# A mixture-of-experts FFN at the end of a cross-attention kernel: eight dense experts with split bf16 rows, and two slots per token with masked fp32 rows

## The chip, the cores and the metric

The kernel runs on one core of one Trainium2 chip. The time is device microseconds (us) of the whole program. A core has five engines that run side by side and wait for each other by semaphores: PE (TensorE, matrix products into PSUM; its weight loads have a row of their own, PEld), DVE (VectorE), ACT (ScalarE), POOL (GpSimd) and SP (SyncE, which here only issues DMAs).

## The reference

1024 tokens of width 128 attend to 6404 context rows (16 heads of width 8); what matters here is the FFN behind it, with F = 512, E = 8 experts, R = 16 low-rank rows for each expert, and the K = 2 best experts of each token:

```
t       = rmsnorm(x) * norm_w                          # 1024 x 128
probs   = softmax(t @ gate_w.T)                        # 8 experts
topw, topi = top_k(probs, 2);  topw /= sum(topw)       # the weight is 0 for the other six experts
h1[e]   = t @ w1.T + 2 * (t @ a1[e].T) @ b1[e].T
h3[e]   = t @ w3.T + 2 * (t @ a3[e].T) @ b3[e].T
act[e]  = silu(h1[e]) * h3[e]                          # 1024 x 512
out_e   = act[e] @ w2.T + 2 * (act[e] @ a2[e].T) @ b2[e].T
x      += sum over e of weight[e] * out_e
```

All inputs and the output are fp32.

## The kernel before, in words

**Attention.** Sixteen heads follow each other. For each head DVE takes row maxima (`max_unit`, L868) of the next head's scores, PE makes scores (L1190) and products with V (L1203), ACT the exponentials (L716). The order of PE's work inside a head is written out by hand in `head` (L1243): a list `stream` of small jobs is spread over the 50 slots of the head by `some`. For the last head there is no next head, so its stream holds other jobs: `left_transposes`, the fourteen blocks of `PREP` (one every third place), and from place 59 on the eight `y_products`. Each `prep` block (L1085) writes one PSUM bank, DVE takes it out (`prep_evac`, L926), and the next block waits for that (`prep_ready`). Blocks 3, 4, 5, 0, 1, 2 are transposes of the FFN's weights. Blocks 6 to 13 (L1104 to L1108) make, for each expert, the product of a2 and b2 out of four fp32 matmuls on a copy of b2 that POOL has masked to the expert's rows (`masked`, L578); DVE scales it (L939) and POOL adds w2 (`w2e`, L587), so that the expert's down-projection is one dense 512 x 128 matrix.

Behind its last `prep_evac` DVE adds up the stored attention sums (`y_sum`, L946 and L947), for which the first `y_products` (L1226) waits.

**Between attention and FFN.** After the last head: softmax division and residual (L955 to L958), statistics, normalisation (L783), eight transposes (L1304), and ACT writes `t_t` with `norm_w` (L733, two halves of 512 tokens, `tt_ready`). This stretch is a chain.

**Low-rank rows as bf16 parts.** PE makes `t @ a1.T` and `t @ a3.T` for all 128 rows of (expert, r) (L1312); ACT and DVE split each into three bf16 parts (L738, L968, L741, L971), SP stores them to DRAM (L438) and loads them back for each expert (L445), so that eight pairs of parts stand on 128 partitions. The factors b1 and b3 are split by POOL (L581 to L584) and go the same way (L427, L431) under the last head. A product of `up` is then one bf16 matmul for 512 columns. Meanwhile PE makes the logits (L1316) and the sixteen dense products `base` (L1326, fp32, 512 columns each), ACT takes them out (L748), and DVE works out the softmax, the two choices (`choice`, L990 to L999) and the weights (L1000 to L1005).

**The FFN's loop.** A unit u is one expert and one half of the tokens, so there are sixteen units with four chunks of F each. For each chunk: `up` on PE (L1340, two bf16 matmuls into `SC`, two banks each, in turn), DVE adds `base` (L1026), ACT takes silu in place (L751), POOL multiplies into `act_t` (L595). `down(u, q)` (L1352) makes four fp32 matmuls for each of four groups of 128 tokens; PE's order is one `up`, then one `down` quarter that lies `DOWN_LAG` = 6 chunks back. `combine(u)` on DVE (L1013) multiplies by the expert's weight and adds to `x_sb`. After the last one SP stores the output (L449).

`SC` has two buffers, `uv_t` three (`HR`), `act_t` two, the down bank two; each is guarded by a semaphore (`uv_ready`, `act_ready`, `down_ps`, `down_used`).

Of the kernel before, what the change touches and what calls it, by code (L numbers as in the profile page):

```python
# [24 lines left out]
def xattn_ffn(nc, x, ctx_in, q_w, q_b, k_w, k_b, v_w, v_b, ln_g, ln_b, tln_g, tln_b,  # L25
              norm_w, w1, w3, w2, gate_w, a1, b1, a3, b3, a2, b2, out):
    fp32 = mybir.dt.float32
    bf16 = mybir.dt.bfloat16
# [76 lines left out]
    la_parts = nc.dram_tensor("la_parts", (2, 3, E * R, T), bf16, kind="Internal").ap()  # L105
    lb_parts = nc.dram_tensor("lb_parts", (2, 3, E * R, F), bf16, kind="Internal").ap()
# [4 lines left out]
    with ctx:  # L111
# [6 lines left out]
        def sem(name):  # L118
# [27 lines left out]
        lb = space1[:, 0:E * F].bitcast(bf16).rearrange("p (m e f) -> p m e f", m=2, e=E)  # L146
        b_split = space1[:, E * F:E * F + 3 * F].bitcast(bf16).rearrange("p (j n) -> p j n", j=3)
        b_res = space1[:, E * F + 3 * F:E * F + 5 * F]
        w2e = space1[:, 2 * E * F:3 * E * F].rearrange("p (e f) -> p e f", e=E)
# [4 lines left out]
        la_split = [space2[:, 1536 * i:1536 * (i + 1)].bitcast(bf16).rearrange("p (s n) -> p s n", s=3)  # L154
                    for i in range(2)]

        base = [w.rearrange("p (c m t) -> p c m t", c=FC, m=2)
                for w in (space1[:, E * F:2 * E * F], space2[:, 3 * T:3 * T + E * F])]
# [29 lines left out]
        expert_mask = sb("expert_mask", [128, E])  # L188
# [16 lines left out]
        masked = space2[:, 4608:4608 + E * D].rearrange("p (e d) -> p e d", e=E)  # L205
# [10 lines left out]
        la_res = [op1_w[:, T:2 * T], op1_w[:, 0:T]]  # L216
        uv_t = op0_w[:, 0:HR * T].rearrange("p (i m t) -> p i m t", i=HR, m=2)
        v_flat = v_all[:, :, :].rearrange("p j d -> p (j d)")
        la = [w.bitcast(bf16).rearrange("p (m t) -> p m t", m=2)
              for w in [v_flat[:, e * T:(e + 1) * T] for e in range(E - 2)] +  # L220
              [v_head[i][:, :, :].rearrange("p j w -> p (j w)")[:, 0:T] for i in range(2)]]
# [30 lines left out]
        la_loaded = [sem(f"la_loaded{e}") for e in range(E)]  # L252
# [26 lines left out]
        def _(sp):  # L279
# [148 lines left out]
            sp.wait_ge(S["b_stored"], 6 * 16)  # L428
            for m in range(2):
                for k, (_, j) in enumerate(TERMS):  # L430
                    sp.dma_start(lb[k * R:(k + 1) * R, m, :, :],  # L431
                                 lb_parts[m, j].rearrange("(e r) f -> r e f", r=R)).then_inc(S["b_loaded"], 16)


            for i, part in enumerate(("la_hi", "la_mid", "la_ready")):
                for m in range(2):
                    sp.wait_ge(S[part], m + 1)
                    sp.dma_start(la_parts[m, i], la_split[m][:, i, :]).then_inc(S["la_stored"], 16)  # L438
            sp.wait_ge(S["la_stored"], 6 * 16)
# [14 lines left out]
        def _(pool):  # L454
# [41 lines left out]
            block_mask(expert_mask, R)  # L496
# [79 lines left out]
            pool.wait_ge(S["prep_ready"], 3)  # L576
            for e in range(E):
                g.tensor_scalar(masked[:, e, :], b2_t[:, :], expert_mask[:, e:e + 1], None,  # L578
                                ALU.mult).then_inc(S["masked_ready"], 1)
            bt = b_t[:, :, :].rearrange("p m f -> p (m f)")  # L580
            step(g.tensor_copy(b_split[:, 0, :], bt))  # L581
            step(g.tensor_tensor(b_res, bt, b_split[:, 0, :], ALU.subtract))
            step(g.tensor_copy(b_split[:, 1, :], b_res))
            g.tensor_tensor(b_split[:, 2, :], b_res, b_split[:, 1, :], ALU.subtract).then_inc(S["bt_split"], 1)  # L584
            for e in range(E):
                pool.wait_ge(S["prep_ready"], 6 + e + 1)
# [13 lines left out]
        def _(act):  # L600
# [135 lines left out]
            for m in range(2):  # L736
                act.wait_ge(S["la_ps"], m + 1)
                s.activation(la_split[m][:, 0, :], SC[:, 1 - m, :], ACT.Copy).then_inc(S["la_hi"], 1)  # L738
            for m in range(2):
                act.wait_ge(S["la_res_done"], m + 1)  # L740
                s.activation(la_split[m][:, 1, :], la_res[m], ACT.Copy).then_inc(S["la_mid"], 1)  # L741
            act.wait_ge(S["lg_sub"], 1)
            s.activation(gt[:, 1, :, :], gt[:, 0, :, :], ACT.Exp).then_inc(S["lg_exp"], 1)
            act.wait_ge(S["b_stored"], 6 * 16)
            for n_b in range(4 * FC):
                hf, c, m = n_b // (2 * FC), n_b // 2 % FC, n_b % 2
                act.wait_ge(S["base_ps"], n_b + 1)
                s.activation(base[hf][:, c, m, :], SCB[:, n_b % 4, :], ACT.Copy).then_inc(S["base_ready"], 1)  # L748
            for n_h in range(2 * E * FC):
                act.wait_ge(S["uv_ready"], n_h + 1)  # L750
                s.activation(uv_t[:, n_h % HR, 0, :], uv_t[:, n_h % HR, 0, :], ACT.Silu).then_inc(S["silu_ready"], 1)  # L751
# [3 lines left out]
        def _(dve):  # L755
# [170 lines left out]
            def prep_evac(i, k):  # L926
# [39 lines left out]
            for m in range(2):  # L966
                dve.wait_ge(S["la_hi"], m + 1)
                v.tensor_tensor(la_res[m], SC[:, 1 - m, :], la_split[m][:, 0, :], ALU.subtract).then_inc(S["la_res_done"], 1)  # L968
            for m in range(2):
                dve.wait_ge(S["la_mid"], m + 1)  # L970
                v.tensor_tensor(la_split[m][:, 2, :], la_res[m], la_split[m][:, 1, :], ALU.subtract).then_inc(S["la_ready"], 1)  # L971


# [6 lines left out]
            lg = MX[:, 2, 0:TA * E].rearrange("p (a e) -> p a e", e=E)  # L980
# [9 lines left out]
            for top in range(2):  # L990
# [6 lines left out]
                link(v.tensor_tensor(choice, choice, over_e(gs[:, 5, :]), ALU.is_equal))  # L997
                if top == 0:
# [3 lines left out]
            for top in range(2):  # L1002
                link(v.tensor_tensor(gs[:, 3 + top, :], gs[:, 3 + top, :], gs[:, 6, :], ALU.mult))
                link(v.tensor_tensor(gt[:, 3 + top, :, :], gt[:, 3 + top, :, :], over_e(gs[:, 3 + top, :]), ALU.mult))
            link(v.tensor_tensor(gt[:, 5, :, :], gt[:, 3, :, :], gt[:, 4, :, :], ALU.add))  # L1005

            def combine(u):

                e, hf = u // 2, u % 2
                dve.wait_ge(S["down_ps"], u + 1)  # L1010
                for q in range(4):
                    a = hf * 4 + q
                    ins = v.scalar_tensor_tensor(x_sb[:, a, :], MX[:, u % 2, q * 128:(q + 1) * 128],  # L1013
                                                 gt[:, 5, a, e:e + 1], x_sb[:, a, :], ALU.mult, ALU.add)
# [3 lines left out]
            for u in range(2 * E):  # L1018
                for c in range(FC):
                    n_h = u * FC + c  # L1020
                    dve.wait_ge(S["h_ps"], n_h + 1)
                    if n_h >= HR:
                        dve.wait_ge(S["act_ready"], n_h - HR + 1)
                    if n_h == 0:
                        dve.wait_ge(S["base_ready"], 4 * FC)
                    v.tensor_tensor(uv_t[:, n_h % HR, :, :].rearrange("p m t -> p (m t)"), SC[:, n_h % 2, :],  # L1026
                                    base[u % 2][:, c, :, :].rearrange("p m t -> p (m t)"),
                                    ALU.add).then_inc(S["uv_ready"], 1)
                    if c == 2 and u >= 2:
# [7 lines left out]
        def _(pe):  # L1037
# [47 lines left out]
            def prep(i, k):  # L1085
# [17 lines left out]
                else:  # L1103
                    e = k - 6  # L1104
# [280 lines left out]
```

## Time and profile before

| | us |
|---|---|
| median of 3 runs (lowest to highest) | 1220.48 (1220.01 to 1222.26) |
| the profiled execution's own time | 1211.17 |
| its span, first to last instruction | 1209.4 |
| PE busy in the span | 1114.4 |
| DVE busy | 1075.4 |
| ACT busy | 975.0 |
| POOL busy | 179.8 |

A profile is one execution; the busy time of PE holds waiting inside its pipeline too, so a busy PE is not a PE at its peak. A clock of 1.00 in a row is PE's full 2.4 GHz, 0.50 is 1.2 GHz. In a timeline's row the numbers are start, length, engine, line, operation, output and input, and how many in a row; in brackets stands the idle time before it and what ended that. An fp32 matmul of the program stands as two instructions of PE, a bf16 matmul as one.

### The profile page before, as it was taken

To read this page: it belongs to the slowest core of one execution; us is meant where nothing else is said; L and a number is where in the kernel's file an instruction comes from. 1 tells how busy PE (TensorE), PEld (TensorE's weight loads), DVE (VectorE), ACT (ScalarE), POOL (GpSimd) and SP (SyncE) were. 2 spreads that over 40 slices of the span, in tenths; PEclk is the share of its full clock that TensorE was granted. 3 is DMA by queue.
4 is the path that set the end of the run, shared out by engine and by line. 5 is a ranking of instruction groups with operands and counts; after the bars stand their busy time and mean duration, and the time that the engine had idled before them with its cause. 6 is when DMAs were issued, how large, how long until landed. Compare 5 with 4: busy or idle time off the path is not lost.

```text
span 1209.4 us, 26500 instructions
## 1 busy us (share of the span) xinstructions
PE 1114.4 (92%) x10744; PEld 415.2 (34%) x10756; DVE 1075.4 (89%) x1199; ACT 975.0 (81%) x1785; POOL 179.8 (15%) x242
## 2 busy tenths in 40 slices
PE   3775899999999999999999999999999999978997
PEld 1432232323232323232222323232323225443776
DVE  7868999999999999999999999999999942136997
ACT  3541699999999999999999999999999996646442
POOL 4771000000000000000000000000000006103886
PEclk8887799999999999999999999999999999978999
DMA  6333005010101111010101010101010004202100
GB/s 179 89 93 90 17 17 102 18 44 17 48 24 48 28 33 36 25 39 22 44 16 45 17 44 17 44 17 44 17 52 23 18 4 97 37 9 96 68 21 18
DMA packets 49338, 51.92 MB, mean 43 GB/s; under 512 B 24044, under 2 KB 38886, under 8 KB 49088
## 3 DMA queue, kind: packets, MB, share of 16 engines
q1 hardware_dynamic: 47911, 49.75, 16.1%
q8 instruction: 84, 1.38, 0.5%
q10 hardware_dynamic: 1304, 0.48, 0.3%
q14 instruction: 39, 0.31, 0.1%
HBM read 39.00 MB, written 10.81 MB: 41 GB/s over the span
## 4 chain that ended last, share of the span: by engine, by line
DVE 69%; PE 14%; POOL 6%; issue 3%; ACT 3%; SPq 3%; DMA 1%; ACTq 1%; POOLq 0%; DVEq 0%
DVE space L868 63%; PE AC L1203 5%; POOL probs L595 3%; PE PS L1190 3%; DVE k_op L1026 3%; ACT probs L716 2%; PE PS L1125 1%; POOL space L524 1%; SPq L311 1%; SPq L323 1%; PE PS L1107 1%; DVE x_sb L1013 1%; PE PS L1352 1%; DMA v_all<-la_parts 1%; POOL space L533 1%
## 5 line engine op out<-in xcount | busy, mean ns | idle before, releaser
L868 DVE TENSOR_REDUCE space<-PS 128x2 f32<-128x984 f32 (+1 forms) x832 | 914.7, 1177 | 19.9 <-PE PS L1125 19.6
L716 ACT ACTIVATE probs<-PS 128x512 f32<-128x512 f32 x1600 | 865.0, 596 | 62.8 <-PE PS L1190 51.7
L1203 PE MATMUL AC<-probs,v_head 128*32 128x256 f32 x6400 | 508.0, 391 | 2.0 <-ACT probs L716 0.6
L1125 PE MATMUL PS<-k_op,q_max 64*128 64x492 bf16 (+1 forms) x1664 | 320.7, 379 | 38.0 <-DVE space L868 24.1
L1190 PE MATMUL PS<-q_exp,k_op 64*128 64x512 bf16 x1600 | 323.3, 388 | 9.5 <-ACT probs L716 9.4
L1203 PEld LDWEIGHTS AC<-probs,v_head 128*32 128x32 f32 x6400 | 127.7, 108 | 253.9 <-issue 139.6
L1190 PEld LDWEIGHTS PS<-q_exp,k_op 64*128 64x128 bf16 x1600 | 80.6, 93 | 341.3 <-ACT probs L716 315.8
L1125 PEld LDWEIGHTS PS<-k_op,q_max 64*128 64x128 bf16 x1664 | 95.1, 109 | 98.0 <-DVE space L868 53.4
L555 POOL TENSOR_TENSOR mparts_all<-negmax,zero 128x8 bf16<-128x8 f32 x16 | 3.2, 202 | 651.0 <-DVE negmax L877 651.0
L595 POOL TENSOR_TENSOR probs<-k_op 128x512 f32<-128x512 f32 x64 | 79.7, 1278 | 88.5 <-ACT k_op L751 88.2
L1026 DVE TENSOR_TENSOR k_op<-PS,space 128x1024 f32<-128x1024 f32 x64 | 74.4, 1217 | 12.7 <-PE PS L1340 9.4
L751 ACT ACTIVATE k_op<-k_op 128x512 f32<-128x512 f32 x64 | 40.4, 631 | 54.0 <-DVE k_op L1026 54.0
L1352 PE MATMUL PS<-space,probs 128*128 128x128 f32 x512 | 68.2, 278 | 3.1 <-POOL probs L595 2.0
L1352 PEld LDWEIGHTS PS<-space,probs 128*128 128x128 f32 x512 | 65.2, 191 | 16.5 <-POOL probs L595 10.2
L514 POOL COPY v_head<-v_all 128x400 f32<-128x400 f32 x16 | 8.3, 518 | 212.9 <-PE AC L1203 189.2
L955 DVE RECIPROCAL rden<-PS 128x48 f32<-128x48 f32 (+1 forms) x3 | 1.3, 424 | 36.7 <-PE PS L1240 36.7
L1340 PE MATMUL PS<-v_all,space 128*128 128x512 bf16 x87 | 29.0, 411 | 4.9 <-DMA v_all<-la_parts 2.4
L1071 PE MATMUL PS<-space,kw_sb 128*128 128x512 f32 (+1 forms) x26 | 17.5, 763 | 5.5 <-ACT space L637 5.4
L1013 DVE SCALAR_TENSOR_TENSOR x_sb<-PS,k_op,x_sb 128x128 f32<-128x128 f32 x64 | 17.9, 340 | 4.8 <-PE PS L1352 4.8
L672 ACT ACTIVATE v_all<-AC 128x512 f32<-128x512 f32 (+1 forms) x13 | 7.4, 569 | 15.6 <-PE AC L1081 15.6
L933 DVE TENSOR_SCALAR b_t<-PS 128x512 f32<-128x512 f32 x2 | 1.4, 691 | 20.6 <-PE PS L1097 20.6
L637 ACT ACTIVATE space<-PS,cols 96x512 f32<-96x512 f32 (+1 forms) x13 | 9.8, 756 | 11.4 <-PE AC L1081 11.4
(184 smaller groups left out, 407.7 us busy)
## 6 DMA issues: line engine op xcount, KB each, us to landing
k_op<-k_parts SPq DMA_DIRECT2D x30, 312.0 KB
k_op<-k_parts SPq DMA_DIRECT2D x30, 192.0 KB
k_parts<-space SPq DMA_DIRECT2D x36, 128.0 KB, 2.3
k_op<-k_parts SPq DMA_DIRECT2D x30, 96.0 KB
v_all<-la_parts SPq DMA_DIRECT2D x24, 96.0 KB
space<-lb_parts SPq DMA_DIRECT2D x16, 128.0 KB, 5.7
q_parts<-space SPq DMA_DIRECT2D x7, 256.0 KB, 3.1
q_max<-q_parts SPq DMA_DIRECT2D x32, 56.0 KB
```

The lines of the kernel that those rows point to most:

```text
L595: g.tensor_tensor(act_t[:, u % 2, c, :], uv_t[:, n_h % HR, 0, :], uv_t[:, n_h % HR, 1, :], ALU.mult).then_inc(S["act_ready"], 1)
L716: s.activation(probs[:, j % PR, hf * HALF:(hf + 1) * HALF], ST[:, st_bank(h, j, hf), :], ACT.Exp).then_inc(exp_done, 1)
L751: s.activation(uv_t[:, n_h % HR, 0, :], uv_t[:, n_h % HR, 0, :], ACT.Silu).then_inc(S["silu_ready"], 1)
L868: v.tensor_reduce(blockmax_v[par][:, c, kb, :], MU[:, u % 2 * 2:u % 2 * 2 + 2, 0:w], axis=AX.X, op=ALU.max).then_inc(mx_done, 1)
L1013: ins = v.scalar_tensor_tensor(x_sb[:, a, :], MX[:, u % 2, q * 128:(q + 1) * 128], gt[:, 5, a, e:e + 1], x_sb[:, a, :], ALU.mult, ALU.add)
L1026: v.tensor_tensor(uv_t[:, n_h % HR, :, :].rearrange("p m t -> p (m t)"), SC[:, n_h % 2, :], base[u % 2][:, c, :, :].rearrange("p m t -> p ...
L1071: p.matmul(SCB[:, 1 + gi % 2, 0:w], kw_sb[:, :], kn_t[:, gi % KNR, 0:w], start=True, stop=True).then_inc(S["k_ps"], 1)
L1125: ins = p.matmul(MU[:, u % 2 * 2 + g, 0:w], q_max[par][rows, :].rearrange("r (p c) -> r c p", c=TA // 2)[:, c, :], k_op[par][rows, n0:n0 + ...
L1190: p.matmul(ST[:, st_bank(h, j, hf), :], k_op[par][rows, j * 128:(j + 1) * 128], q_exp[par][rows, :], start=True, stop=True).then_inc(st_do ...
L1203: ins = p.matmul(AC[32 * q:32 * q + VW, c0:c1], v_head[par][:, j, :], probs[:, j % PR, hf * HALF + c0:hf * HALF + c1], start=(k == 0 and p ...
L1340: ins = p.matmul(SC[:, n_h % 2, m * HALF:(m + 1) * HALF], lb[:, m, e, c * 128:(c + 1) * 128], la[e][:, m, hf * HALF:(hf + 1) * HALF], star ...
L1352: ins = p.matmul(MX[:, u % 2, q * 128:(q + 1) * 128], act_t[:, u % 2, c, q * 128:(q + 1) * 128], w2e[:, e, c * 128:(c + 1) * 128], start=( ...
```

## The change

A unit is now one slot (first or second choice of each token) and one half of the tokens: four units in place of sixteen. What an expert's own low-rank rows were is now one set of 128 rows, (expert, r), in which all rows but those of the token's chosen expert are zero.

- Removed: blocks 7 to 13 of `PREP`, `masked`, `w2e`, the split of b1 and b3 and of the low-rank rows with all their DMAs (L424 to L445), the mask `expert_mask`, the sums L1004 and L1005.
- `prep` block 6 transposes a2 (`a2_t`); b2 is scaled by 2 as it is taken out.
- Logits come first after `t_t`, into the bank `AC`. Then for each half: eight `base_products`, two `low_rank` (fp32, 512 columns), two `slot_columns` (four fp32 matmuls of 128 x 128 with the identity, which turn the choices that POOL has spread over r (`spread`) into a mask with (expert, r) on partitions). ACT takes each of these banks out (`aux_evac`).
- DVE multiplies low-rank rows and mask (`slot_rows`, four 128 x 512 products for each half). The second half's are placed behind the first chunk's addition (`if i == 0: slot_rows(1)`).
- `up` is two fp32 matmuls of 512 columns. `um_products` (new) is four fp32 matmuls of 512 columns for each unit, `act @ a2`; DVE masks the result (`um_rows`); `down` has w2 itself and a fifth matmul, of `um_t` and b2. `combine` takes the weight of the slot.
- The loop has 16 chunks in place of 64; `um_products` stands at the first of the four places of `down`, then two quarters, one, one. `DOWN_LAG` is 5.

```diff
-    PREP = [3, 4, 5, 0, 1, 2] + list(range(6, 6 + E))
-    TERMS = [(i, j) for i in range(3) for j in range(3)][:128 // R]
-    DOWN_LAG = FC + 2
+    PREP = [3, 4, 5, 0, 1, 2, 6]
+    SLOTS = 2
+    DOWN_LAG = FC + 1
...
-            sp.wait_ge(S["bt_split"], 1)
-            for m in range(2):
-                for j in range(3):
-                    sp.dma_start(lb_parts[m, j], b_split[:, j, m * F:(m + 1) * F]).then_inc(S["b_stored"], 16)
...
-                        sp.dma_start(la[e][ks[0] * R:(ks[-1] + 1) * R, m, :], src).then_inc(la_loaded[e], 16)
...
-            for e in range(E):
-                g.tensor_scalar(masked[:, e, :], b2_t[:, :], expert_mask[:, e:e + 1], None,
-                                ALU.mult).then_inc(S["masked_ready"], 1)
...
-                g.tensor_tensor(w2e[:, e, :], w2e[:, e, :], w_t[:, 2, :], ALU.add).then_inc(S["prep_sum"], 1)
-            for n_h in range(2 * E * FC):
+            def spread(hf, sl):
+                pool.wait_ge(S["choice_ready"], sl + 1)
+                a = slice(hf * 4, hf * 4 + 4)
+                g.tensor_copy(choice_x[:, sl, a, :, :], gt[:, 3 + sl, a, :].unsqueeze(3).to_broadcast([128, 4, E, R])
+                              ).then_inc(S["spread_ready"], 1)
+            for hf in range(2):
+                for sl in range(SLOTS):
+                    spread(hf, sl)
+            for n_h in range(2 * SLOTS * FC):
...
+            for hf in range(2):
+                half = slice(hf * HALF, (hf + 1) * HALF)
+                for n_b in range(hf * 2 * FC, (hf + 1) * 2 * FC):
+                    base_evac(n_b)
+                for m in range(2):
+                    aux_evac(4 * hf + m, la_sb[:, m, half])
+                for sl in range(SLOTS):
+                    aux_evac(4 * hf + 2 + sl, slot_t[:, sl, half])
...
-            for m in range(2):
-                dve.wait_ge(S["la_hi"], m + 1)
-                v.tensor_tensor(la_res[m], SC[:, 1 - m, :], la_split[m][:, 0, :], ALU.subtract).then_inc(S["la_res_done"], 1)
...
+            def slot_rows(hf):
+                half = slice(hf * HALF, (hf + 1) * HALF)
+                for sl in range(SLOTS):
+                    dve.wait_ge(S["aux_ready"], 4 * hf + 3 + sl)
+                    for m in range(2):
+                        ins = v.tensor_tensor(la_slot[:, sl, m, half], la_sb[:, m, half], slot_t[:, sl, half], ALU.mult)
+                    ins.then_inc(S["slot_ready"], 1)
+            def um_rows(u):
+                hf, sl = u // SLOTS, u % SLOTS
+                dve.wait_ge(S["um_ps"], u + 1)
+                if u >= 2:
+                    dve.wait_ge(S["down_ps"], u - 1)
+                v.tensor_tensor(um_t[:, u % 2, :], MX[:, 2, :], slot_t[:, sl, hf * HALF:(hf + 1) * HALF],
+                                ALU.mult).then_inc(S["um_ready"], 1)
...
+            slot_rows(0)
+            for i in range(NU * FC + DOWN_LAG + 4):
+                if i < NU * FC:
...
+                    v.tensor_tensor(uv_t[:, i % HR, :, :].rearrange("p m t -> p (m t)"), SC[:, i % 2, :],
+                                    base[hf][:, c, :, :].rearrange("p m t -> p (m t)"),
+                                    ALU.add).then_inc(S["uv_ready"], 1)
+                if i == 0:
+                    slot_rows(1)
+                u, step_ = (i - DOWN_LAG) // 4, (i - DOWN_LAG) % 4
+                if step_ == 0 and 0 <= u < NU:
+                    um_rows(u)
+                if step_ == 3 and 0 <= u < NU:
+                    combine(u)
...
-                    for c in range(FC):
-                        ins = p.matmul(bank[:, c * 128:(c + 1) * 128], a2_nat[:, c * 128:(c + 1) * 128],
-                                       masked[:, e, :], start=True, stop=True)
+                    for c in range(FC):
+                        ins = p.transpose(bank[:, c * 128:(c + 1) * 128], a2_nat[:, c * 128:(c + 1) * 128], ident[:, :])
...
+            for hf in range(2):
+                for n_b in range(hf * 2 * FC, (hf + 1) * 2 * FC):
+                    base_products(n_b)
+                for m in range(2):
+                    low_rank(hf, m)
+                for sl in range(SLOTS):
+                    slot_columns(hf, sl)
...
                 for m in range(2):
-                    ins = p.matmul(SC[:, n_h % 2, m * HALF:(m + 1) * HALF], lb[:, m, e, c * 128:(c + 1) * 128],
-                                   la[e][:, m, hf * HALF:(hf + 1) * HALF], start=True, stop=True)
+                    ins = p.matmul(SC[:, n_h % 2, m * HALF:(m + 1) * HALF], b_t[:, m, c * 128:(c + 1) * 128],
+                                   la_slot[:, sl, m, hf * HALF:(hf + 1) * HALF], start=True, stop=True)
...
+            def um_products(u):
+                pe.wait_ge(S["act_ready"], (u + 1) * FC)
...
+                for c in range(FC):
+                    ins = p.matmul(MX[:, 2, :], a2_t[:, c, :], act_t[:, u % 2, c, :], start=(c == 0), stop=(c == FC - 1))
+                ins.then_inc(S["um_ps"], 1)
             def down(u, q):
                 if q == 0:
-                    pe.wait_ge(S["act_ready"], (u + 1) * FC)
+                    pe.wait_ge(S["um_ready"], u + 1)
...
-            for i in range(2 * E * FC + DOWN_LAG):
-                if i < 2 * E * FC:
+            for i in range(NU * FC + DOWN_LAG):
+                if i < NU * FC:
                     up(i // FC, i % FC)
-                if i >= DOWN_LAG:
-                    down((i - DOWN_LAG) // 4, (i - DOWN_LAG) % 4)
+                u, step_ = (i - DOWN_LAG) // 4, (i - DOWN_LAG) % 4
+                if i >= DOWN_LAG and step_ == 0:
+                    um_products(u)
+                elif i >= DOWN_LAG:
+                    for q in ((0, 1), (2,), (3,))[step_ - 1]:
+                        down(u, q)
```

## Rows read from the trace of the kernel before

**Rows 1.** A stretch: us, busy (x count) of PE, PEld, DVE, ACT, POOL; clock; DMA share; GB/s.

```profile
1120.00:1140.00 20.00, 19.29 (x136) 15.65 (x137) 19.14 (x30) 8.20 (x13) 17.22 (x15) 1.00 0.19 67
```

**Rows 2.** Timeline: two quarters of `down` on PEld; the last four on PE.

```profile
1114.85 1.08 PEld L1352 LDWEIGHTS PS<-space,probs 128*128 128x128 f32 x8
...
1116.17 1.08 PEld L1352 LDWEIGHTS PS<-space,probs 128*128 128x128 f32 x8
...
1201.20 3.84 PE L1352 MATMUL PS<-space,probs 128*128 128x128 f32 x32 [1.59 <-POOL probs L595]
```

**Rows 3.** Groups by form, 1106 to 1205 us: busy, mean ns, idle before and releaser.

```profile
L595 POOL TENSOR_TENSOR probs<-k_op 128x512 f32<-128x512 f32 x64 | 79.7, 1278 | 88.5 <-ACT k_op L751 88.2 <-PE PS L1352 0.4
L1026 DVE TENSOR_TENSOR k_op<-PS,space 128x1024 f32<-128x1024 f32 x64 | 74.4, 1217 | 12.7 <-PE PS L1340 9.4 <-POOL probs L595 2.8 <-DVE x_sb L1013 0.2
...
L751 ACT ACTIVATE k_op<-k_op 128x512 f32<-128x512 f32 x64 | 40.4, 631 | 54.0 <-DVE k_op L1026 54.0
```

**Rows 4.** Groups: PE's expert blocks; then ACT's exponentials at 1010 to 1031, 1050 to 1066 us.

```profile
L1107 PE MATMUL PS<-space,a_nat 128*128 128x128 f32 x64 | 9.3, 288 | 0.0
...
L716 ACT ACTIVATE probs<-PS 128x512 f32<-128x512 f32 x26 | 13.8, 599 | 7.9 <-PE PS L1190 7.9
...
L716 ACT ACTIVATE probs<-PS 128x512 f32<-128x512 f32 x30 | 15.5, 602 | 1.3 <-PE PS L1190 0.8
```

**Rows 5.** Timeline of ACT in the last head: gap at a transposing block, at an expert block.

```profile
1005.25 1.08 ACT L716 ACTIVATE probs<-PS 128x512 f32<-128x512 f32 x2 [0.44 <-PE PS L1190]
...
1013.81 1.09 ACT L716 ACTIVATE probs<-PS 128x512 f32<-128x512 f32 x2 [0.99 <-PE PS L1190]
```

**Rows 6.** Timeline: POOL's last two sums, DVE's second attention sum, the first `y_products`.

```profile
1027.71 1.27 POOL L587 TENSOR_TENSOR space<-space,w_t 128x512 f32<-128x512 f32 x1 [0.71 <-DVE space L939]
1030.77 2.18 POOL L587 TENSOR_TENSOR space<-space,w_t 128x512 f32<-128x512 f32 x1 [1.78 <-DVE space L939]
...
1031.73 2.29 DVE L947 TENSOR_TENSOR space<-space 15x1024 f32<-15x1024 f32 x1
...
1034.18 0.34 PE L1226 MATMUL PS<-k_op,q_max 8*128 8x432 bf16 x1 [1.27 <-DVE space L947]
```

**Rows 7.** Timeline: narrow fp32 products at the low clock, low-rank rows, logits.

```profile
1069.45 0.55 PEld L1238 LDWEIGHTS PS<-sum_sel,sums 128*128 128x128 f32 x2
1069.88 0.55 PEld L1240 LDWEIGHTS PS<-sum_sel,sums 128*128 128x128 f32 x2
...
1081.67 5.42 PE L1312 MATMUL PS<-probs,a_t 128*128 128x512 f32 x8
...
1086.92 1.85 PE L1316 MATMUL PS<-gate_t,probs 128*128 128x8 f32 x16
```

**Rows 8.** Timeline: ACT behind two base products; DVE's first logits step, second choice's end.

```profile
1097.57 0.60 ACT L748 ACTIVATE space<-PS 128x512 f32<-128x512 f32 x1 [0.26 <-PE PS L1326]
1098.43 0.60 ACT L748 ACTIVATE space<-PS 128x512 f32<-128x512 f32 x1 [0.26 <-PE PS L1326]
...
1091.67 0.22 DVE L978 TENSOR_REDUCE gs<-PS 128x8 f32<-128x64 f32 x1
...
1095.79 0.22 DVE L997 TENSOR_TENSOR k_op<-k_op,gs 128x64 f32<-128x64 f32 x1
```

**Rows 9.** Timeline: the first `up`; a DVE sum of 384 columns from SBUF.

```profile
1105.91 1.49 PE L1340 MATMUL PS<-v_all,space 128*128 128x512 bf16 x3 [2.38 <-DMA v_all<-la_parts]
...
1073.41 0.56 DVE L958 TENSOR_TENSOR x_sb<-x_sb,k_op 128x384 f32<-128x384 f32 x1
```

**Rows 10.** Stretches as in rows 1: PE's clock as it falls and rises.

```profile
1084.00:1085.00 1.00, 1.00 (x2) 0.34 (x1) 0.00 (x0) 0.00 (x0) 0.00 (x0) 0.50 0.00 0
...
1105.50:1106.00 0.50, 0.09 (x1) 0.21 (x3) 0.00 (x0) 0.00 (x0) 0.00 (x0) 0.68 0.19 74
...
1112.50:1113.00 0.50, 0.37 (x2) 0.11 (x2) 0.50 (x2) 0.40 (x1) 0.50 (x1) 0.99 0.18 70
...
1201.00:1202.00 1.00, 0.80 (x7) 0.80 (x8) 0.00 (x0) 0.00 (x0) 0.15 (x1) 1.00 0.00 0
```

More of the change, by code:

```diff
@@ L145, in xattn_ffn @@
         q_t = space1[:, NT * L + KNR * MB:NT * L + KNR * MB + T]
[L146 to L149, printed above, removed]
+        base = [space1[:, i * FC * T:(i + 1) * FC * T].rearrange("p (c m t) -> p c m t", c=FC, m=2)
+                for i in range(2)]
+        la_slot = space1[:, 2 * FC * T:2 * FC * T + 4 * T].rearrange("p (s m t) -> p s m t", s=SLOTS, m=2)
         space2 = sb("space2", [128, 7680])
@@ L153, in xattn_ffn @@
         y_den = space2[0:H - 1, 2 * T:4 * T].rearrange("p (i t) -> p i t", i=2)
[L154 to L158, printed above, removed]
+        la_sb = space2[:, 0:2 * T].rearrange("p (m t) -> p m t", m=2)
+        slot_t = space2[:, 2 * T:4 * T].rearrange("p (s t) -> p s t", s=SLOTS)
+        um_t = space2[:, 4 * T:4 * T + 2 * HALF].rearrange("p (i t) -> p i t", i=2)
         k_split = [space2[:, 1536 * i:1536 * (i + 1)].bitcast(bf16).rearrange("p (s n) -> p s n", s=3)
@@ L215, in xattn_ffn @@
         zt = op1_w[:, 0:T].rearrange("p (a d) -> p a d", a=TA)
-        la_res = [op1_w[:, T:2 * T], op1_w[:, 0:T]]
         uv_t = op0_w[:, 0:HR * T].rearrange("p (i m t) -> p i m t", i=HR, m=2)
         v_flat = v_all[:, :, :].rearrange("p j d -> p (j d)")
-        la = [w.bitcast(bf16).rearrange("p (m t) -> p m t", m=2)
-              for w in [v_flat[:, e * T:(e + 1) * T] for e in range(E - 2)] +
-              [v_head[i][:, :, :].rearrange("p j w -> p (j w)")[:, 0:T] for i in range(2)]]
+        choice_x = v_flat[:, 0:2 * TA * E * R].rearrange("p (s a e r) -> p s a e r", s=SLOTS, a=TA, e=E)
         gt = op1_w[:, T + 2 * HALF:T + 2 * HALF + 8 * TA * E].rearrange("p (i a e) -> p i a e", i=8, a=TA)
@@ L1306, in _, with base_products @@
                     ins.then_inc(S["tt_ps"], 1)
-            for m in range(2):
-                for hf in range(2):
-                    if m == 0:
-                        pe.wait_ge(S["tt_ready"], hf + 1)
-                    ins = p.matmul(SC[:, 1 - m, hf * HALF:(hf + 1) * HALF], a_t[:, m, :],
-                                   t_t[:, hf * HALF:(hf + 1) * HALF], start=True, stop=True)
-                ins.then_inc(S["la_ps"], 1)
             for a in range(TA):
-                ins = p.matmul(MX[:, 2, a * E:(a + 1) * E], t_t[:, a * 128:(a + 1) * 128], gate_t[:, :],
+                if a % 4 == 0:
+                    pe.wait_ge(S["tt_ready"], a // 4 + 1)
+                ins = p.matmul(AC[:, a * E:(a + 1) * E], t_t[:, a * 128:(a + 1) * 128], gate_t[:, :],
                                start=True, stop=True)
             ins.then_inc(S["lg_ps"], 1)
-            pe.wait_ge(S["la_res_done"], 2)
-            for n_b in range(4 * FC):
+            def base_products(n_b):
                 hf, c, m = n_b // (2 * FC), n_b // 2 % FC, n_b % 2
@@ L1325, in _, with aux_free, low_rank, slot_columns @@
                     pe.wait_ge(S["base_ready"], n_b - 3)
-                p.matmul(SCB[:, n_b % 4, :], w_t[:, m, c * 128:(c + 1) * 128],
+                p.matmul(SCB[:, (n_b + 2) % 4, :], w_t[:, m, c * 128:(c + 1) * 128],
                          t_t[:, hf * HALF:(hf + 1) * HALF], start=True, stop=True).then_inc(S["base_ps"], 1)
+            def aux_free(i):
+                if i >= 3:
+                    pe.wait_ge(S["aux_ready"], i - 2)
+            def low_rank(hf, m):
+                i = 4 * hf + m
+                aux_free(i)
+                p.matmul(MX[:, i % 3, :], a_t[:, m, :], t_t[:, hf * HALF:(hf + 1) * HALF],
+                         start=True, stop=True).then_inc(S["aux_ps"], 1)
+            def slot_columns(hf, sl):
+                i = 4 * hf + 2 + sl
+                aux_free(i)
+                pe.wait_ge(S["spread_ready"], 2 * hf + sl + 1)
+                for q in range(4):
+                    ins = p.matmul(MX[:, i % 3, q * 128:(q + 1) * 128],
+                                   choice_x[:, sl, hf * 4 + q, :, :].rearrange("p e r -> p (e r)"), ident[:, :],
+                                   start=True, stop=True)
+                ins.then_inc(S["aux_ps"], 1)
+            for hf in range(2):
[5 more added lines that the diff above has]
+                    slot_columns(hf, sl)
             pe.wait_ge(S["base_ready"], 4 * FC)
-            pe.wait_ge(S["b_loaded"], 16 * 2 * len(TERMS))
             def up(u, c):
-                e, hf = u // 2, u % 2
+                hf, sl = u // SLOTS, u % SLOTS
                 n_h = u * FC + c
```

106 lines of the change are left out of this document (33 added, 73 removed).

## The prediction

> **What bounds the kernel now.** I read the stretches first, then the timeline of the last 200 us, then single groups. Up to the last head nothing is touched, so the question is what the FFN and the last head are worth. In the FFN's loop [rows 1] PE and DVE are both busy 19 us of 20, and the work of every engine goes with the number of units, sixteen. The loop starts at 1105.91 with a wait for a DMA, the expert's copies of the split rows [rows 9], and PE ends at 1201.20 + 3.84 = 1205.04 [rows 2]. So 99.1 us lie between. In the last head PE spends 9.3 us on the expert blocks [rows 4]. The reader is to see what that does to ACT: beside them its 26 exponentials have 7.9 us of idle time, later 30 of them have 1.3; each gap ends with PE.
>
> **The last head.** Seven of the eight expert blocks go and the eighth becomes a transposing block. An expert block costs ACT 0.89 to 0.99 us, a transposing one 0.44 [rows 5]; the eight gaps add up to 7.5, so 7.5 - 0.4 = 7.1 us are saved. Without such blocks the exponentials run at ACT's own pace [rows 4], so what is late next is ACT itself. DVE's evacuations then end seven blocks earlier, and the addition of the attention sums behind them no longer holds the first `y_products`: 1.3 us more [rows 6]. Sum: -8.4; bounds -6 (a fifth of the gaps stays) and -9. POOL's masks and sums and SP's transfers there were not awaited any more; they are worth nothing. Between 1034 and 1081 us the chain is the same.
>
> **From `t_t` to the loop.** PE goes on at 1081.67 as before [rows 7]. Now the logits come first, sixteen instructions at the low clock. A pair of narrow ones takes 1069.88 - 1069.45 = 0.43 us there [rows 7], so 8 x 0.43 = 3.4 (at the full clock 1.85). Then 16 base products and 4 low-rank ones. ACT's evacuations start every 0.86 us because PE delivers one every 0.86 [rows 8]: 20 x 0.86 = 17.2. The slot columns are 16 fp32 matmuls of 128 columns; 16 such in the last quarters took 3.84 us [rows 2], 0.24 each: 3.8. The clock: the eight low-rank instructions took 5.42 us where 8 x 0.43 = 3.4 is their price at 2.4 GHz; they began at 0.50 [rows 7, 10]. The same 2.0 us now fall on the first base products (bounds 0, if the clock rises during the logits, and 3.4, if they run as long at 1.2 GHz as the loop did before, 7 us [rows 10]). Start of the loop: 1081.67 + 3.4 + 17.2 + 3.8 + 2.0 = 1108.1, or 2.2 later than before. So the split rows' whole detour through DRAM is paid for by the fp32 products and masks in its place: no gain here. The choices are no bound: DVE needs 1096.0 - 1091.7 = 4.3 us to the second choice [rows 8], POOL four copies of 512 columns, each priced at its 1.28 us for a product of that width at most [rows 3], while PE has 12 us of work before the first mask.
>
> **The loop.** PE's work: 32 `up` and 16 `um` products of 512 columns, 48 x 0.86 = 41.2; `down` has 4 x 4 x 5 = 80 small ones, 80 x 0.24 = 19.2 (lower bound from the period of a quarter, 1116.17 - 1114.85 = 1.32 less two bf16 products, each a quarter of 0.86: 0.89 / 4 = 0.22). DVE has 16 x 1.22 [rows 3], four masks and four `combine`, about 27 us in all, so PE alone is the bound; ACT (0.63) and POOL (1.28) for each chunk fit into PE's 3 us.
>
> Stalls of PE. At the start `slot_rows(1)`, four products of 512 columns from SBUF, stands between the first and second addition. 384 columns take 0.56 [rows 9], so 0.69 each and 2.8 together. PE has two buffers: `up` 0 to 2 run until 5.2 us after the start, the second addition ends at 1.7 + 0.2 + 1.2 + 2.8 + 1.2 = 7.1, so `up` 3 waits 2.0 us. Beside it falls POOL's first product. In rows 6, POOL's last sum, 1.27 us otherwise, took 2.18 beside DVE's attention sums from SBUF, and DVE's second sum of 1024 columns took 2.29 where an addition from PSUM of that length takes 1.22 [rows 3]. So one POOL product may hold DVE for its 1.28 us: the stall is 2.0 to 3.2, and I take 3.2. The Trainium skill, SBUF — State Buffer, section Who interferes with whom, says that a DVE instruction with two SBUF inputs and a GpSimd instruction that reads SBUF exclude each other; by that rule the stall would be 3.2, without it 2.0, and the trace above agrees with the rule. Later units hide this: `up` of one unit lies under `um` and `down` of the unit before. At the end nothing covers the last chunk: 0.2 + 1.2 (DVE) + 0.7 (ACT) + 1.4 (POOL) = 3.5 behind the last `up`, of which two quarters (2 x 5 x 0.24) cover 2.4, so 1.1; then `um_rows` between `um` and `down`, 0.7 + 0.2 = 0.9. Together 2.0.
>
> The clock again: before the loop PE stood 2.38 us [rows 9], the clock fell to 0.50 and was back 7 us later [rows 10]; 1.59 us before the last quarters [rows 2] left it at 1.00 [rows 10]. The stall of 2.0 to 3.2 us lies on both sides of that. I take that it falls, and price it at 5 us at half rate, 2.5 us lost (bounds 0 and 3.4).
>
> Loop: 41.2 + 19.2 + 3.2 + 2.0 + 2.5 = 68.1, so PE ends at 1176.2 in the old head's time, against 1205.04: -28.8. The last `combine` and the store are the same. **Sum: -28.8 - 8.4 = -37.2.** On the profiled execution's own time, 1211.17, this is 1174; that execution was 9.3 us under the median of the runs shown, 1220.48, and I subtract from the median: 1183.3 us.
>
> **The rivals.** (a) No fall of the clock and no exclusion of POOL and DVE: -2.5 - 1.2, 1179.6. For it speaks the 1.59 us that did no harm; against it rows 6. (b) The small fp32 products are bound by their weight loads and both stalls lie at their upper ends. Eight loads took 1.08 [rows 2], 0.27 for a matmul: 96 x 0.03 = 2.9, and 0.9 for the clock: 1187.1. Against it, 0.24 was measured with nothing else on PE. (c) The last head gives nothing back, as what looked like PE's gaps would be ACT's anyway: 1183.3 + 8.4 = 1191.7. Against it stand the 30 exponentials with hardly a gap [rows 4]. (d) **Slower than before:** the clock stays at 0.50 from the logits to the end, as it did through the narrow products of rows 7. Then PE's 17.2 + 3.8 + 41.2 + 19.2 = 81.4 us take as long again, less the 4.5 counted: 1260. It decides once 37.2 + 4.5 = 41.7 us of this work, half of it, run at half rate. Against it the loop before, mixed with the same fp32 products, had 1.00 throughout [rows 1]. That the change does not do what it says I give no chance of its own: the loop has a fourth of the chunks by its bounds.
>
> **How the numbers follow.** Forecast 0.45, (a) 0.25, (b) 0.15, (c) 0.08, (d) 0.03, the rest, mixtures of them, 0.04. The likeliest gives 1183.3. The range takes in (a) with its lower bounds (a clock that rises during the logits, 2.0, and 0.22 for the small products, 1.9) at about 1176 and (c) at 1192; (d) is left out. About 0.2% is what a measurement of this kernel can tell from no change. All cases but (d) are far beyond it: faster 0.96, slower 0.03, within 0.2% 0.01.
>
> **What the profile would show.** Right: no L1107-like blocks and ACT without gaps of 0.9 us in the last head; the sixteen base products with a first one or two of twice the length; the loop starting 2 us later behind the last head's end than before, with no wait for a DMA; `up` and `um` at 0.86 each; one idle stretch of PE of 2 to 3 us behind the third `up`, that ends with DVE, and a clock of 0.50 behind it; PE busy otherwise up to two short waits near the end; a loop of 65 to 70 us. Wrong: PE waiting for DVE or POOL in every unit, a clock of 0.50 for more than some 7 us in the loop, masks that arrive late from POOL, or a last head no shorter than before.

## The result and the profile after

| | before | after |
|---|---|---|
| median of the timed executions, us | 1220.24 (1219.55 to 1222.26) | 1171.16 (1169.87 to 1171.76) |
| profiled execution, us | 1211.17 | 1171.17 |
| span, us | 1209.4 | 1169.4 |

The ratio is 0.9594, with a 95% interval from 0.9577 to 0.961: 49.1 us less, where 37.2 were forecast and the range began at about 1176. Between the two profiled executions lie 40.0 us, near the forecast; the other 9 are the distance of the first profile of before from the timed executions. The timed executions of the kernel before come in two groups, 11 of 46 between 1210 and 1213 us and 35 between 1219 and 1226, while the profile shown ahead of the prediction belongs to the first; the four executions of the changed kernel lie together.

Where the time of the changed kernel lies, by the two profiles (us; the forecast's terms beside them; the evacuation is ACT's copy of the sums out of PSUM):

| stretch | before | after | change | forecast |
|---|---|---|---|---|
| start to the evacuation of the last head's sums (L696; after: L657) | 1066.84 | 1059.16 | -7.7 | -8.4 |
| from there to PE's first work on `t_t` | 14.8 | 13.2 | -1.6 | 0 |
| from there to the first `up` | 24.2 | 26.6 | +2.3 | +2.2 |
| first `up` to the end of PE | 99.1 | 66.1 | -33.0 | -31.0 |

The last head: the timeline of ACT from the transposing blocks on, then the groups of ACT between 1013 and 1027 us (busy and mean ns, idle before).

```profile
1005.81 1.09 ACT L677 ACTIVATE probs<-PS 128x512 f32<-128x512 f32 x2 [0.44 <-PE PS L1171]
...
1009.84 1.09 ACT L677 ACTIVATE probs<-PS 128x512 f32<-128x512 f32 x2 [0.48 <-PE PS L1171]
1011.32 2.06 ACT L677 ACTIVATE probs<-PS 128x512 f32<-128x512 f32 x4 [0.39 <-PE PS L1171]
1013.87 13.71 ACT L677 ACTIVATE probs<-PS 128x512 f32<-128x512 f32 x26 [0.49 <-PE PS L1171]
```

```profile
L677 ACT ACTIVATE probs<-PS 128x512 f32<-128x512 f32 x27 | 14.0, 603 | 0.8 <-PE PS L1171 0.5
```

Where 26 exponentials had 7.9 us of idle time [rows 4], 27 have 0.8. The pair at 1005.81 stood at 1005.25 before [rows 5]; from it to the evacuation of the last sums are 53.35 us, against 61.59: 8.2 less. DVE's attention sums and PE's first `y_products`, in the timeline:

```profile
1013.59 1.22 DVE L916 TENSOR_TENSOR space<-space 120x1024 f32<-120x1024 f32 x1
1014.72 1.21 DVE L917 TENSOR_TENSOR space<-space 15x1024 f32<-15x1024 f32 x1
...
1026.49 0.35 PE L1207 MATMUL PS<-k_op,q_max 8*128 8x432 bf16 x1
```

The second sum takes 1.21 us with POOL idle, against 2.29 [rows 6], and PE does not wait in front of L1207; before it waited 1.27.

The way to the loop, timeline:

```profile
1072.34 3.54 PE L1292 MATMUL AC<-gate_t,probs 128*128 128x8 f32 x16
...
1075.73 9.48 PE L1301 MATMUL PS<-probs,w_t 128*128 128x512 f32 x16
...
1088.55 7.03 PE L1301 MATMUL PS<-probs,w_t 128*128 128x512 f32 x16
...
1098.92 5.32 PE L1345 MATMUL PS<-space,b_t 128*128 128x512 f32 x12
```

The logits run at the low clock, 3.5 us against 1.85 [rows 7]; the first eight base products take 9.5 us and the second eight, at 1.00, take 7.0: 2.4 us for the clock, 2.0 were forecast. No DMA is waited for.

The start of the loop: timeline of DVE and PE, then the stretches (us, busy and count of PE, PEld, DVE, ACT, POOL; clock; DMA).

```profile
1088.56 2.50 DVE L974 TENSOR_TENSOR space<-space 128x512 f32<-128x512 f32 x4 [5.82 <-ACT space L709]
...
1101.98 3.55 DVE L974 TENSOR_TENSOR space<-space 128x512 f32<-128x512 f32 x4
...
1102.81 1.58 POOL L556 TENSOR_TENSOR probs<-k_op 128x512 f32<-128x512 f32 x1 [20.08 <-ACT k_op L721]
...
1106.73 7.11 PE L1345 MATMUL PS<-space,b_t 128*128 128x512 f32 x12 [2.49 <-DVE k_op L1007]
```

```profile
1106.00:1107.00 1.00, 0.27 (x1) 0.27 (x2) 1.00 (x2) 0.29 (x1) 0.00 (x0) 1.00 0.00 0
...
1108.00:1109.00 1.00, 1.00 (x2) 0.33 (x1) 0.00 (x0) 0.46 (x1) 1.00 (x2) 0.50 0.00 0
...
1112.00:1113.00 1.00, 1.00 (x4) 0.52 (x3) 0.84 (x1) 0.00 (x0) 0.73 (x1) 1.00 0.00 0
```

Alone, four mask products take 2.50 us; beside POOL's first product they take 3.55, and POOL 1.58 in place of 1.27. PE waits 2.49 us behind them, and the clock falls to 0.50 for 3.4 us. After that PE has no wait until the last chunk. Two quarters of `down`, timeline:

```profile
1118.83 1.05 PE L1367 MATMUL PS<-w_t,probs 128*128 128x128 f32 x8
1119.72 0.39 PE L1369 MATMUL PS<-b_t,space 128*128 128x128 f32 x2
1119.94 1.06 PE L1367 MATMUL PS<-w_t,probs 128*128 128x128 f32 x8
```

A quarter starts 1.11 us behind the one before: five fp32 matmuls of 0.22 us, the lower bound of the forecast.

### The profile page after: what moved, and what is told of

Its sections match the earlier page's. It is cut to its first block, busy times and chain, and to the rows that moved or that the text cites. A ratio compares the mean times of both kernels' runs of the same rounds, so it can differ in the third digit from the quotient of the medians.

```text
span 1169.4 us, 25317 instructions
## 1 busy us (share of the span) xinstructions
PE 1081.5 (92%) x10344; PEld 376.4 (32%) x10344; DVE 1007.0 (86%) x1101; ACT 945.8 (81%) x1741; POOL 100.4 (9%) x175
## 3 DMA queue, kind: packets, MB, share of 16 engines
q1 hardware_dynamic: 41703, 41.10, 13.4%
## 4 chain that ended last, share of the span: by engine, by line
DVE 69%; PE 19%; issue 3%; ACT 3%; SPq 2%; POOL 2%; ACTq 1%; DMA 0%; POOLq 0%; DVEq 0%
DVE space L838 65%; PE AC L1184 5%; PE PS L1171 3%; ACT probs L677 2%; PE PS L1345 2%; PE PS L1106 2%; PE PS L1301 1%; PE PS L1357 1%; PE PS L1367 1%; POOL space L488 1%; SPq L300 1%; SPq L312 1%; DVE space L772 1%; DVE bn L778 0%; ACTq L576 0%
## 5 line engine op out<-in xcount | busy, mean ns | idle before, releaser
L721 ACT ACTIVATE k_op<-k_op 128x512 f32<-128x512 f32 x16 | 10.1, 630 | 43.3 <-DVE k_op L1007 43.3
L1007 DVE TENSOR_TENSOR k_op<-PS,space 128x1024 f32<-128x1024 f32 x16 | 19.5, 1222 | 29.0 <-PE PS L1345 29.0
L1345 PE MATMUL PS<-space,b_t 128*128 128x512 f32 x64 | 31.2, 624 | 2.5 <-DVE k_op L1007 2.5
L556 POOL TENSOR_TENSOR probs<-k_op 128x512 f32<-128x512 f32 x16 | 20.5, 1286 | 52.5 <-ACT k_op L721 52.5
L1367 PEld LDWEIGHTS PS<-w_t,probs 128*128 128x128 f32 x128 | 16.2, 192 | 5.4 <-issue 3.8
L1367 PE MATMUL PS<-w_t,probs 128*128 128x128 f32 x128 | 17.0, 276 | 0.8 <-DVE space L983 0.8
L488 POOL TENSOR_SCALAR space<-space,stat 128x96 f32<-128x96 f32 x26 | 17.5, 684 | 0.0
```

The source lines that it names most:

```text
L488: ins = g.tensor_scalar(ctx_sb[:, j, :], ctx_sb[:, j, :], stat[:, 0, j:j + 1], stat[:, 3, j:j + 1], ALU.subtract, ALU.mult)
L1007: v.tensor_tensor(uv_t[:, i % HR, :, :].rearrange("p m t -> p (m t)"), SC[:, i % 2, :], base[hf][:, c, :, :].rearrange("p m t -> p (m t)") ...
L1345: ins = p.matmul(SC[:, n_h % 2, m * HALF:(m + 1) * HALF], b_t[:, m, c * 128:(c + 1) * 128], la_slot[:, sl, m, hf * HALF:(hf + 1) * HALF], ...
L1367: p.matmul(MX[:, u % 2, q * 128:(q + 1) * 128], act_t[:, u % 2, c, q * 128:(q + 1) * 128], w_t[:, 2, c * 128:(c + 1) * 128], start=(c == 0 ...
```

## The experiments

Each was timed beside the kernel before on the same chip, 1 to 4 in one set and 5 to 8 in a second. The changed kernel was not timed again, so differences from its 1171.16 us are between sets; the median of the kernel before was 1220.24 us beside it, 1221.13 in the first set and 1222.29 in the second.

**1. The kernel before, once more.** No edit.

> The kernel before, unchanged. The profiled execution of before took 1211.17 us, the timed ones 1220; the changed kernel's profiled and timed executions agree at 1171. Theory A: most executions of the kernel before spend 9 us more than the profiled one did, at a place that this new profile shows: its span is about 1218 us, and the 9 us lie in the FFN, in the detour of the split rows or behind the wait before the loop, in which the clock falls. Theory B: the surplus lies in the attention that both kernels share; then it cannot explain the size of the gain. Theory C: profiling itself shortens this kernel: the new profile has a span of 1209 again while its timed runs take 1220.

Ten executions: three between 1210.91 and 1212.60 us, seven between 1219.72 and 1224.61; median 1222.24. This profile has a span of 1219.9. Its timeline of PE where the first `y_products` come, and its stretches; ahead of them one stretch of the first profile, behind the same wait:

```profile
1034.00:1050.00 16.00, 15.82 (x129) 9.20 (x129) 0.03 (x1) 6.88 (x13) 0.00 (x0) 1.00 0.11 15
```

```profile
1034.38 0.34 PE L1226 MATMUL PS<-k_op,q_max 8*128 8x432 bf16 x1 [1.27 <-DVE space L947]
1034.64 0.75 PE L1228 MATMUL PS<-v_left,k_op 64*128 64x144 f32 x2
1035.32 0.79 PE L1230 MATMUL PS<-ident,space 120*128 120x128 f32 x2
```

```profile
1033.00:1034.00 1.00, 0.10 (x2) 0.00 (x0) 1.00 (x1) 1.00 (x3) 0.15 (x1) 1.00 1.15 129
1034.00:1035.00 1.00, 0.62 (x3) 0.45 (x3) 0.23 (x1) 0.14 (x1) 0.00 (x0) 0.89 1.13 130
1035.00:1036.00 1.00, 1.00 (x4) 0.54 (x3) 0.00 (x0) 0.00 (x0) 0.00 (x0) 0.50 1.12 128
...
1055.00:1060.00 5.00, 5.00 (x28) 2.84 (x28) 0.00 (x0) 1.08 (x2) 0.00 (x0) 0.50 0.00 0
...
1066.00:1068.00 2.00, 1.90 (x20) 0.68 (x20) 0.00 (x0) 2.00 (x5) 0.00 (x0) 1.00 0.00 0
```

The wait is the same 1.27 us as in the first profile [rows 6], where the clock stayed at 1.00. Here it falls to 0.50 behind the wait and stays there for 30 us, with PE busy all the time. ACT's exponentials of that stretch wait for PE, and the evacuation of the last sums comes at 1079.6, against 1066.8. From the first y product to it are 45.2 us here and 32.7 there: the low clock costs 12.5. So the first part of theory A held, but not its place: the surplus lies in the last head, not in the FFN. Theory C is out: a profile can show the longer execution too.

**2. The second half's masks later** in the changed kernel.

```diff
-                if i == 0:
+                if i == 4:
                     slot_rows(1)
```

> The changed kernel with the second half's four mask products behind the fifth addition of the loop in place of the first. Theory A: the stall of 2.5 us in front of the fourth chunk's product and the 3.2 us of low clock behind it (1.6 us lost) go: 1171.2 - 4.1 = 1167.1 us. Rival: the stall only moves to the first um product, which then waits for the fourth chunk's product from POOL, or the clock falls elsewhere: under 1.5 us gained, 1169.7 or more.

1166.99 us (1166.60 to 1168.14), 4.2 less than the changed kernel, as theory A had it; in the profiles the loop shrinks by the same 4.2, from 66.1 to 61.9 us. The only waits of PE left in the loop are the two at the end, and its clock is 1.00 to the end; two stretches where the stall was:

```profile
engine line waited for: us in total, times, longest us
PE PS L1357 <- POOL probs L556: 1.1, 1, 1.1
PE PS L1367 <- DVE space L983: 0.8, 1, 0.8
```

```profile
1098.00:1106.00 8.00, 8.00 (x29) 4.17 (x28) 3.67 (x3) 4.14 (x7) 2.54 (x2) 1.00 0.00 0
1106.00:1114.00 8.00, 8.00 (x20) 3.44 (x19) 7.31 (x8) 1.62 (x3) 3.82 (x4) 1.00 0.00 0
```

This version computes the same as the changed kernel and is faster.

**3. Seven blocks back in the last head** of the changed kernel.

```diff
-    PREP = [3, 4, 5, 0, 1, 2, 6]
+    PREP = [3, 4, 5, 0, 1, 2] + [7] * 7 + [6]
...
+                elif k == 7:
+                    for c in range(FC):
+                        ins = p.matmul(bank[:, c * 128:(c + 1) * 128], a2_nat[:, c * 128:(c + 1) * 128], ident[:, :],
+                                       start=True, stop=True)
```

> The changed kernel with seven blocks of four fp32 matmuls, each taken out by DVE, put back into the last head; their result is written over by the eighth block and used by nobody. Theory A: the last head grows by what the change took from it, 7 to 8.4 us, with gaps of 0.9 us between ACT's exponentials and a wait of the first y products for the attention sums: 1178.5 to 1179.6 us. Rival: the blocks lie under ACT's work: 1171 to 1173 us.

1177.20 us (1176.48 to 1178.41): 6.0 more. The gaps of 0.89 to 0.99 us between exponentials are back, so the blocks lie on the path; but the wait for the sums is not, as its timeline shows:

```profile
1013.99 1.09 ACT L677 ACTIVATE probs<-PS 128x512 f32<-128x512 f32 x2 [0.99 <-PE PS L1175]
1015.97 2.06 ACT L677 ACTIVATE probs<-PS 128x512 f32<-128x512 f32 x4 [0.89 <-PE PS L1175]
...
1031.42 1.21 DVE L917 TENSOR_TENSOR space<-space 15x1024 f32<-15x1024 f32 x1
...
1032.77 0.34 PE L1211 MATMUL PS<-k_op,q_max 8*128 8x432 bf16 x1 [0.19 <-DVE space L917]
```

The blocks are the same to DVE, yet L917 takes 1.21 us and PE waits 0.19: what this kernel lacks is POOL's sum beside it (experiment 7 tries that). Theory A is right in kind and was too high: it had a wait of 1.3 us in its upper figure, and took 7.1 for gaps that are 6.5 here, as seven blocks came back and not eight. The clock did not fall here.

**4. and 5. `up` in bf16,** first alone, then with the later masks. The lower parts of the split are left out in both.

```diff
-        la_slot = space1[:, 2 * FC * T:2 * FC * T + 4 * T].rearrange("p (s m t) -> p s m t", s=SLOTS, m=2)
+        la_slot = space1[:, 2 * FC * T:2 * FC * T + 2 * T].bitcast(bf16).rearrange("p (s m t) -> p s m t", s=SLOTS, m=2)
-        b_t = sb("b_t", [128, 2, F])
+        b_t = sb("b_t", [128, 2, F], bf16)
```

> The changed kernel with the masked low-rank rows and the factors b1 and b3 rounded to bf16, so that an up product is one bf16 matmul; the lower parts of the split are left out. Theory A: PE alone bounds the loop; 32 products get 0.64 us shorter, 20.6 us in all: 1150.6 us. Rival: additions, silu and products chained between engines bound a unit once it is shorter than 15 us, so that under 10 us are gained: 1161 us or more.

> Both earlier edits of the changed kernel together: masked rows and b1, b3 rounded to bf16 (the lower parts of the split are left out), and the second half's masks behind the fifth addition. With bf16 alone 10.9 us were gained where PE's work shrank by 20.6; its profile shows a stall of 4.0 us and the clock at 0.50 behind it for some 11 us. Theory A: the rest was lost to that stall and that clock; without them 1167.0 - 20.6 + 2.5 (short waits of each unit for POOL and DVE, 2.7 + 1.8 there against 1.1 + 0.8) = 1149 us. Rival: the chain between engines is the bound of the shorter loop: no less than 1156 us.

1160.31 us (1158.99 to 1161.76) and 1156.66 (1154.83 to 1156.99): 10.9 and 10.3 less than the same kernel with fp32, where PE's work shrank by 20.6 by theory A's count. The first lies between the two theories, next to the rival; the second at the rival. PE's waits in the loop of the second, and a stretch of it:

```profile
engine line waited for: us in total, times, longest us
PE PS L1357 <- POOL probs L556: 2.9, 4, 1.3
PE PS L1345 <- DVE k_op L1007: 2.6, 4, 0.9
PE PS L1367 <- DVE space L983: 1.8, 4, 0.8
```

```profile
1106.00:1110.00 4.00, 3.25 (x4) 1.51 (x5) 4.00 (x4) 0.23 (x1) 2.36 (x2) 0.50 0.00 0
```

Every one of the four units now waits for POOL and DVE, 7.3 us in all against 1.9 in experiment 2, and the clock falls behind the short waits of the first unit all the same, for about 7 us. 5.4 us of waits and some 3 for the clock are most of the 10.3 that are missing; where the rest lies was not tried. So fp32 on PE is the bound of the changed loop, but with little room under it: half the saving is lost, the larger part of it to waits in the chain from PE over DVE and ACT to POOL.

**6. The kernel before with the first `y_products` six places later.**

```diff
-                    stream += [lambda: None] * (59 - len(stream))
+                    stream += [lambda: None] * (65 - len(stream))
```

> The kernel before with the y products six places later in the last head's list (65 for 59), so that DVE's sums are done when the first of them comes. In the new profile of before the clock falls at 1034.9 us, behind PE's wait of 1.27 us in front of the first y product, and stays at 0.50 to 1065 us; in the profile first shown the same wait left it at 1.00. Theory A: that wait is what lets the clock fall in most executions: without it all executions take about 1210 us, median 1208 to 1211, and none is near 1220. Rival: the y products themselves, narrow fp32 matmuls, let it fall wherever they stand: the median stays at 1218 to 1222.

1208.55 us (ten executions, 1207.39 to 1210.25), ratio to the kernel before 0.9915 (0.9885 to 0.9946): no execution lies near 1220 any more. DVE's second sum still takes 2.29 us there, but no one waits for it, and the clock is 1.00 from 1000 to 1060 us. Timeline and a stretch:

```profile
1032.46 2.29 DVE L947 TENSOR_TENSOR space<-space 15x1024 f32<-15x1024 f32 x1
...
1035.69 0.35 PE L1226 MATMUL PS<-k_op,q_max 8*128 8x432 bf16 x1
```

```profile
1040.00:1045.00 5.00, 5.00 (x39) 2.88 (x38) 0.00 (x0) 2.93 (x6) 0.00 (x0) 1.00 0.00 0
```

Theory A, and against the rival: the narrow products alone do not let the clock fall.

**7. The kernel before with POOL's eighth sum held back.**

```diff
                 pool.wait_ge(S["prep_ready"], 6 + e + 1)
+                if e == E - 1:
+                    pool.wait_ge(S["y_sum"], 1)
```

> The kernel before with POOL's eighth sum of w2 held back until DVE has added the attention sums, which takes POOL's read of SBUF away from beside DVE's. Theory A: DVE's second sum takes 1.2 us in place of 2.3, PE waits 0.2 us in front of the first y product in place of 1.27, and the clock stays up: median 1208 to 1211 us. Rival: the second sum takes 2.3 us without POOL too, or the shorter wait changes nothing for the clock: median 1218 to 1222 us.

1209.98 us (ten executions, 1207.70 to 1211.85), ratio 0.9921 (0.9886 to 0.9955). Timeline of DVE and PE:

```profile
1031.26 1.22 DVE L948 TENSOR_TENSOR space<-space 120x1024 f32<-120x1024 f32 x1
1032.39 1.21 DVE L949 TENSOR_TENSOR space<-space 15x1024 f32<-15x1024 f32 x1
...
1033.74 0.34 PE L1228 MATMUL PS<-k_op,q_max 8*128 8x432 bf16 x1 [0.19 <-DVE space L949]
```

With POOL away the second sum takes 1.21 us in place of 2.29, the wait shrinks from 1.27 to 0.19, and 12.3 us are gone from the median: one POOL instruction beside a DVE instruction was behind them. The Trainium skill, SBUF — State Buffer, section Who interferes with whom, says that a DVE instruction with two SBUF inputs and a GpSimd instruction that reads SBUF exclude each other. This run agrees: L949 has two inputs in SBUF, POOL's sum reads SBUF, and apart from it L949 is 1.08 us shorter.

**8. The wait put back into the changed kernel:** ten additions that nobody reads in front of DVE's sums.

```diff
             dve.wait_ge(y_loaded, 48)
+            for w in [T] * 9 + [T // 4]:
+                link(v.tensor_tensor(space2[0:D - DH, 6656:6656 + w], y_num[0:D - DH, 0, 0:w], y_num[0:D - DH, 1, 0:w], ALU.add))
```

> The changed kernel with ten additions into memory that nobody reads in front of DVE's two attention sums, some 11.6 us of DVE's work, so that PE waits about 1.3 us again for the first y product. Theory A: the wait lets the clock fall in the last head in most executions, as it does before: 1.3 us and another 9 to 12, median 1181 to 1184 us, with single executions near 1172.5. Rival: the fall belongs to something else that the change removed, such as the denser mix of blocks ahead of the y products: 1172 to 1174 us.

1185.20 us (four executions, 1184.88 to 1185.75), 14.0 more than the changed kernel. Timeline and stretches:

```profile
1028.98 0.34 PE L1209 MATMUL PS<-k_op,q_max 8*128 8x432 bf16 x1 [1.32 <-DVE space L919]
```

```profile
1028.00:1030.00 2.00, 1.02 (x4) 0.64 (x5) 0.83 (x1) 0.69 (x2) 0.00 (x0) 0.89 0.00 0
1030.00:1032.00 2.00, 2.00 (x12) 0.95 (x12) 0.00 (x0) 0.00 (x0) 0.00 (x0) 0.50 0.00 0
```

Theory A; its range was 1 us too low. The additions cost ACT nothing up to the wait: its 26 exponentials there take 13.71 us, as without them. From the first y product to the evacuation of the last sums are 44.05 us, against 32.67 in the changed kernel, so the clock costs 11.4 and the wait 1.3; 1.1 us this execution was late already ahead of the additions.

## Why the prediction was wrong

**The step that failed** is the last of the sum: that the profiled execution was 9.3 us under the median, "and I subtract from the median". The distance was taken for a constant that both kernels share. It was a cost of the kernel before that most of its executions pay in the last head and the profiled one did not, and the change takes it away. That the profile on hand was of the rarer kind was chance; 37.2 is a fair forecast for such executions alone, where the profiles differ by 40.0.

**Where that cost sits** the prediction had read, and sized at a tenth: DVE's addition of the sums "no longer holds the first `y_products`: 1.3 us more". The wait goes, as forecast. POOL's sums, which the prediction put at nothing, are what made it that long: with the eighth held back it is 0.19 us (experiment 7). In most executions before, however, the clock fell behind it (so by their times; one was profiled) and PE ran 30 us of the last head at 1.2 GHz. Without the wait the kernel before takes 1208.55 us (experiment 6), 13.7 less than beside it in the same set; with the wait, the changed kernel takes 14.0 more, 12.7 of them for the wait and the clock (experiment 8). From 1208.55 to 1171.16 are 37.4 us, the rest of the change; without its 1.3 for the wait the forecast for it is 35.9. The prediction looked for a fall of the clock behind the stall in the loop alone; rows 10 would have allowed the same question for rows 6, and the gap between profile and median was the sign that something was missing.

**Point by point.** The expert blocks: right in kind, ACT's gaps are gone; from the same pair of exponentials on the last head is 8.2 us shorter, forecast 8.4 (the table's 7.7 holds 0.56 by which that pair came later), and experiment 3 gives 6.0 of it back. Between 1034 and 1081 the chain was to be the same, and it is: the 1.6 us in the table are the first profile's own. There the clock fell 1.2 us behind the evacuation of the last sums, and the stretch from it to PE's first work on `t_t` took 14.8 us; experiments 1, 6 and 7, also of the kernel before, have 13.3, 13.2 and 13.4, as the changed kernel has 13.2. From `t_t` to the loop: +2.3 against +2.2, with the clock's part 2.4 against 2.0. The loop: 66.1 us against 68.1; the small products took 0.22 each, not 0.24 (1.4 us), the first stall 2.49 and not 3.2, the low clock behind it 3.4 us, 1.7 lost and not 2.5; the waits at the end 1.1 and 0.8, as forecast. These come to 3.0 us less, the loop to 2.0; where the other 1.0 lies no run shows. That the four masks and that clock cost this is shown by experiment 2, 4.2 us. POOL and DVE did get in each other's way there (3.55 us for 2.50), by 1.05 of the 1.28 us allowed; the masks alone took 2.50 and not 2.8.

**The rivals.** (a), no fall of the clock in the loop and no exclusion of POOL and DVE, did not come, nor (b), (c) or (d): the small products ran at their lower bound, the last head did give its time back, and the clock rose after the first base products. None of them held what decided, the clock in the last head of the kernel before.

## What to carry to other kernels

Where the profiled execution and the timed ones differ by more than the timed ones among themselves, the difference may belong to a place in one of the kernels, as it did here; find that place before subtracting. Price a wait of PE by what it does to the clock too: 1.3 us here cost 12 to 14, with narrow products behind it. A DVE instruction with two SBUF inputs beside one of POOL that reads SBUF can be what makes such a wait; here, holding the POOL instruction back was worth 12.3 us, and placing PE's products later 13.7.

## What the runs showed that was not expected

A clock of 0.50 can hold for 30 us with PE busy throughout (1035 to 1065 us in experiment 1), while the y products and narrow V products run; in the loops it was back after 3 to 10 us (10 in experiment 4). By their times, the same wait of 1.27 us let the clock fall in seven of ten executions of the kernel before and left it up in three; one of 1.32 us let it fall in all four of experiment 8, one of 0.19 in none of the ten of experiment 7. The wait for the DMA before the loop of the kernel before is no surer: 2.38 us of it let the clock fall in the first profile, while behind 1.96 and 2.12 us it stood at 1.00 in experiments 1 and 6. What decides between the executions of one kernel no run here shows.
